# Scores of an attention over half the contraction rows: two 64-row halves of the array over two banks, and fewer semaphore clearings

## Chip, cores and metric

The kernel runs on the 8 cores of one Trainium2 chip. Each core computes 4 of the 32 batch elements and exchanges nothing with the others. The metric is the device time of one execution in microseconds (us), that of the slowest core.

## What is computed

A decoder of two layers on x (32 x 56 tokens x 128 features) with a context of 1500 positions: state-space mixer, cross attention, experts, gated recurrence, a second cross attention, experts. Each adds to x after a layer norm. The change concerns the second cross attention:

```python
proj = concatenate([q, k, v], axis=1) @ Wqkv + bqkv      # q: 56 tokens, k = v = context, 1500
proj = proj.reshape(Bq, -1, 3, 32, 4)                    # 32 heads of 4 features
scores = einsum('bqhd,bkhd->bhqk', qp, kp) / sqrt(4)
scores = where(key_padding_mask | attn_mask, -1e9, scores)
y = einsum('bhqk,bkhd->bqhd', softmax(scores), vp)
return y.reshape(Bq, 56, 128) @ Wo + bo
```

## The kernel before

Everything is kept transposed, features on the partitions, the 4 x 56 = 224 tokens of a core on the free axis. The stages follow one another (`build`), each in a `Region` that owns its semaphores; when a region ends, GpSimd clears them and all engines meet at a barrier (`Region.__exit__`, L28 to L32). Each stage is written out engine by engine, so the order of the lines is the order of the instructions, and semaphores tie the engines together. Nothing is scheduled by a planner.

In the second attention (`cross1`, L1686) the 32 heads are 4 groups of 8. A unit is one batch element and one group, 16 units in all. Its 1500 keys are 12 tiles of 125, taken two at a time: 6 steps per unit, 96 steps in all (`END`), numbered i. Queries and keys are split into bf16 terms, and the products of the terms that matter are summed within one contraction over the 128 partitions. These products are spread over two sides. Side y has the masks and the shift in rows 0 to 63 and two terms in rows 64 to 127. Side x (`k_x`, `s_x`) has four terms of 32 features (8 heads x 4), 32 rows each. In `s_x` each head's queries are kept on its own rows and are zero on the others, so that 8 heads x 56 tokens = 448 columns come out of one matmul.

What a step does on TensorE (the loop over `STEPS`, from L1928):

- pass B (`pass_b`, L1864): the scores of the two key tiles of step i, side x and side y added up in two banks of PSUM (`s_ps`). ScalarE turns them into exponentials (`p`, L2026).
- laying a row (`lay_row`, L1848), once per unit: the row maxima go to row 0 of side y as the shift of the exponential. ScalarE copies them there (`copy_row`, L1997).
- pass A (`pass_a`, L1813): side y alone for a tile pair some nine steps ahead. VectorE takes its running maximum (`maximum`, L2141).
- turning the maxima (`turn`, L1835), once per unit, for VectorE's reduction (`reduce_row`).
- the products (`product`, L1888) of step i - 1 with the values: four matmuls, each into its own strip of 32 partitions.

Pass A ends at step 86, since no tiles are left for it. The lines of pass B:

```python
for side, keys_side, queries in ((0, k_x, s_x), (1, k_y, s_y)):
    if side == 1 and t == 0:
        pe.wait_ge(shift_laid, n + 1)
    for k in range(2):
        at = KP * (2 * t + k)
        mm = nc.tensor.matmul(s_ps[:, 2 * (m % 2) + k, 0:GQ], keys_side[b % len(keys_side)][:, g, at:at + KL],
                              queries[b % len(queries)][:, g, :, :].rearrange("p h s -> p (h s)"),
                              start=(side == 0), stop=(side == 1))
```

Ahead of step 0 the queries are made: four matmuls (`query`), VectorE adds the bias (`live_query`), ScalarE rounds to the first term (L1977), VectorE subtracts (`rest_of_query`), ScalarE and GpSimd make the lower terms, and ScalarE scales them into `s_x` (`prepare_x`, L1991). In the meantime TensorE runs the first six tile pairs of pass A (steps -6 to -1). The rows of side x are loaded by SP (`KeyLoads.load_x`, L1657) from the keys' terms, 16 transfers for each batch element.

## Time and profile before

| | us |
|---|---|
| median of 3 runs | 478.05 (477.24 to 479.55) |
| the profiled execution | 477.58 |
| its span, slowest core (core 5) | 475.8 (cores: 471.2 to 475.8) |
| granted clock of TensorE on that core | 0.967 of full speed |
| TensorE, VectorE, ScalarE, GpSimd busy | 441.0, 322.2, 256.1, 183.4 |
| first and last step of pass B begin | 253.92, 431.44 |

The time of an execution is that of the slowest core, with 1.8 us around its span. Busy times are shares of the span, and TensorE's are those of overlapping records: a matmul counts from its start until its results are written, and the next one starts meanwhile. What it costs is the distance between starts.

### The profile page before, as it was taken

The numbers are of one execution on the slowest core, as the hardware profiler recorded it, in microseconds if no ns is written. First come the engines' busy times: TensorE is split into PE (matmuls) and PEld (weight loads), VectorE is DVE, ScalarE is ACT, GpSimd is POOL, SyncE is SP. The second block draws the span as 40 slices with busy tenths as digits, with TensorE's granted clock in tenths as the row PEclk, the third lists the DMA queues.
The fourth block names the chain that finished last, engine by engine and source line by source line (L and its number), as shares of the span: only waits on it lengthen the run. The fifth ranks groups of instructions, "written<-read, shape, count | busy, mean of one in ns | idle before, by whom it ended". The sixth has DMA issues, their size and how long they took to land. (4 is left out here: it accounts for less than half of the span.)

```text
span 475.8 us, 9047 instructions; the slowest of 8 cores (471.2 to 475.8 us)
## 1 busy us (share of the span) xinstructions
PE 441.0 (93%) x3069; PEld 290.3 (61%) x3069; DVE 322.2 (68%) x703; ACT 256.1 (54%) x512; POOL 183.4 (39%) x340
## 2 busy tenths in 40 slices
PE   8699978999999979987779999999999999997896
PEld 7366655899999868987645333333333333334896
DVE  5577946999999726733595777777677676764542
ACT  4889922334444425644354677777576555552331
POOL 1074400777777612420365796322222222230400
PEclk9889999999999999998777999999999999999899
DMA  7860002333100009638140006761050000000800
GB/s 130 284 174 9 0 34 76 114 115 96 59 3 1 0 1 267 160 77 173 45 107 0 1 10 148 158 150 41 1 131 1 2 1 1 1 2 0 265 2 11
DMA packets 20807, 33.94 MB, mean 71 GB/s; under 512 B 4985, under 2 KB 12590, under 8 KB 20762
## 3 DMA queue, kind: packets, MB, share of 16 engines
q1 hardware_dynamic: 20362, 32.53, 26.0%
q0 software_dynamic: 400, 0.84, 0.9%
q8 instruction: 25, 0.41, 0.3%
q14 instruction: 20, 0.16, 0.1%
HBM read 20.63 MB, written 0.11 MB: 44 GB/s over the span
## 5 line engine op out<-in xcount | busy, mean ns | idle before, releaser
L2152 DVE TENSOR_TENSOR cross_top<-cross_a_ps,cross_top 125x448 bf16<-125x448 f32 x154 | 88.9, 620 | 47.0 <-PE cross_a_ps L1831 47.0
L2026 ACT ACTIVATE cross_p<-cross_s_ps 125x896 f32<-125x896 f32 x96 | 87.5, 913 | 47.8 <-PE cross_s_ps L1882 47.7
L1539 POOL TENSOR_TENSOR cross_ring<-cross_ring,cross_shift 125x224 f32<-125x224 f32 x87 | 63.8, 768 | 28.7 <-ACT cross_shift L1513 16.7
L2094 POOL COPY cross_v<-all_v 125x64 f32<-125x64 f32 x96 | 22.6, 239 | 106.0 <-PE cross_o_ps L1902 104.5
L1481 PE MATMUL cross_o_ps<-cross_ctx_n,cross_ring 125*112 125x129 f32 x384 | 57.1, 276 | 0.7 <-ACT cross_ring L1524 0.6
L1902 PE MATMUL cross_o_ps<-cross_p,cross_v 125*20 125x224 f32 x768 | 55.3, 359 | 1.0 <-ACT cross_p L2026 1.0
L1481 PEld LDWEIGHTS cross_o_ps<-cross_ctx_n,cross_ring 125*112 125x112 f32 x384 | 52.2, 176 | 3.7 <-ACT cross_ring L1524 1.4
L1831 PE MATMUL cross_a_ps<-cross_s_y,keys_k_y 128*128 128x448 bf16 x186 | 52.5, 361 | 1.7 <-DVE cross_top L2152 0.9
L1882 PE MATMUL cross_s_ps<-cross_s_x,all_k_both 128*128 128x448 bf16 x192 | 53.4, 360 | 0.0
L1446 PE MATMUL cross_s_ps<-cross_q,context_ctx_t 128*125 128x224 f32 x192 | 51.5, 358 | 1.5 <-PEq L31 1.5
L1882 PE MATMUL cross_s_ps<-cross_s_y,keys_k_y 128*128 128x448 bf16 x192 | 52.4, 355 | 0.0
L1567 DVE TENSOR_TENSOR cross_top<-cross_top,cross_ring 125x224 f32<-125x224 f32 x88 | 45.0, 511 | 0.1
L1553 DVE SCALAR_TENSOR_TENSOR cross_ring<-cross_mask,cross_s_ps 125x224 f32<-125x224 uint8 x96 | 36.4, 380 | 9.8 <-PE cross_s_ps L1446 9.8
L1524 ACT ACTIVATE cross_ring<-cross_ring 125x224 f32<-125x224 f32 x96 | 33.2, 384 | 17.5 <-POOL cross_ring L1539 14.9
L1902 PEld LDWEIGHTS cross_o_ps<-cross_p,cross_v 125*20 125x20 f32 x768 | 13.3, 97 | 31.5 <-issue 28.8
L1882 PEld LDWEIGHTS cross_s_ps<-cross_s_x,all_k_both 128*128 128x128 bf16 x192 | 11.5, 99 | 33.8 <-issue 27.8
L1446 PEld LDWEIGHTS cross_s_ps<-cross_q,context_ctx_t 128*125 128x125 f32 x192 | 29.0, 188 | 4.6 <-DVE cross_ring L1553 2.5
L1204 POOL TENSOR_TENSOR mamba_outp<-mamba_state,mamba_c 128x456 f32<-128x456 f32 x15 | 17.3, 1154 | 37.5 <-DVE mamba_state L1302 37.3
L1831 PEld LDWEIGHTS cross_a_ps<-cross_s_y,keys_k_y 128*128 128x128 bf16 x186 | 17.2, 99 | 20.7 <-DVE cross_top L2152 3.9
L1882 PEld LDWEIGHTS cross_s_ps<-cross_s_y,keys_k_y 128*128 128x128 bf16 x192 | 18.7, 98 | 17.9 <-ACT cross_s_y L2001 0.8
L87 ACT ACT_TABLE_LOAD x6 | 7.7, 1283 | 28.1 <-PEq L31 27.3
L2149 DVE CAST cross_top<-cross_a_ps 125x448 bf16<-125x448 f32 x32 | 18.5, 619 | 2.8 <-PE cross_a_ps L1831 2.5
(365 smaller groups left out, 756.3 us busy)
## 6 DMA issues: line engine op xcount, KB each, us to landing
experts_w<-in_L_ffn_W SPq DMA_DIRECT2D x8, 512.0 KB, 11.3
cross_ctx_n<-in_ctx_n SPq DMA_DIRECT2D x4, 750.0 KB
all_k_both<-keys_k_hi SPq DMA_DIRECT2D x32, 93.8 KB
all_k_both<-keys_k_mid SPq DMA_DIRECT2D x32, 93.8 KB
cross_mask<-in_mask SPq DMA_DIRECT2D x4, 656.2 KB
keys_k_y<-all_hidden SPq DMA_DIRECT2D x4, 656.2 KB
context_ctx_t<-in_ctx_t SPq DMA_DIRECT2D x3, 750.0 KB, 10.5
experts_gu<-in_L_ffn_gate_up_w SPq DMA_DIRECT2D x4, 512.0 KB
```

Source lines behind the costliest of these rows:

```text
L1446: nc.tensor.matmul(s_ps[m % NS][0:KP, 0:HQ], ctx_t[:, n // 2, t, :], queries(n), start=True, stop=True).then_inc(scores, 1)
L1481: mm = nc.tensor.matmul(sums(n)[:, g, :], ring[:, m % RING, HP * g:HP * g + HP], ctx_n[:, n // 2, t, :], start=False, stop=(t == KT - 1 an ...
L1524: nc.scalar.activation(ring[:, i % RING, :], ring[:, i % RING, :], ACT.Exp).then_inc(exped, 1)
L1539: nc.gpsimd.tensor_tensor(ring[:, m % RING, :], ring[:, m % RING, :], shift[m // KT % 2][:, :], ALU.add).then_inc(shifted_p, 1)
L1553: nc.vector.scalar_tensor_tensor(out=ring[:, m % RING, :], in0=mask[:, b % 3, t, first:first + HQ], scalar=-BIG, in1=s_ps[m % NS][0:KP, 0: ...
L1567: nc.vector.tensor_tensor(top[n % 2][:, :], top[n % 2][:, :], ring[:, m % RING, :], ALU.max).then_inc(maxed, 1)
L1831: nc.tensor.matmul(a_banks(m)[:, k, 0:GQ], k_y[b % 3][:, g, at:at + KL], s_y[b % 3][:, g, :, :].rearrange("p h s -> p (h s)"), start=True, ...
L1882: mm = nc.tensor.matmul(s_ps[:, 2 * (m % 2) + k, 0:GQ], keys_side[b % len(keys_side)][:, g, at:at + KL], queries[b % len(queries)][:, g, : ...
L1902: mm = nc.tensor.matmul(o_ps[32 * j:32 * j + (DH + 1) * HT, 0:HT * S], v_1[:, m % NV, HT * j:HT * j + HT, :].rearrange("p h c -> p (h c)") ...
L2026: nc.scalar.activation(p[m % NP][:, :, :], s_ps[0:KP, 2 * (m % 2):2 * (m % 2) + 2, 0:GQ], ACT.Exp)\
L2094: nc.gpsimd.tensor_copy(v_1[:, m % NV, :, 0:DH].rearrange("p (k h) c -> p k h c", k=2), keys.v[:, b, 2 * t:2 * t + 2, 32 * g:32 * g + 32] ...
L2152: nc.vector.tensor_tensor(top[n % 2][:, k, :], bank, top[n % 2][:, k, :], ALU.max)\
```

## The change

1. Side x is stored with the four terms of a feature next to each other: row 4c + term in place of 32 term + c (`load_x`, and the query weights `w_x`, bias and masks alike). So rows 0 to 63 hold heads 0 to 3 of the group, rows 64 to 127 heads 4 to 7, and `s_x` has 4 x 56 columns in place of 8 x 56, as each half of the rows has its own four heads.
2. Pass B starts with side y. Side x follows in two rounds of two matmuls with 64 rows and 224 columns. In the first, the lower rows write bank 0 and the upper rows bank 1; in the second it is the other way round. A semaphore, `half_x`, is waited for between them. Between the rounds stands pass A's matmul for bank 0, or, from step 87, the products of step i - 1. Pass A's matmul for bank 1 follows the second round.
3. Laying a row moves from behind pass B to ahead of it.
4. The queries of x and y are made apart. Those of y, only over 64 rows, no longer pass through ScalarE. The subtractions go to GpSimd.
5. Regions can hand their semaphores to an outer one: the stages gru, cross1, experts1 and the one around the keys clear nothing at their end and have no barrier there.

```diff
     def __exit__(self, *a):
         if self.sems:
             self.nc.clear_and_free_semaphores(self.sems)
             self.nc.all_engine_barrier()
...
     def sem(self, name):
-        self.sems.append(self.nc.alloc_semaphore(f"{self.name}_{name}"))
-        return self.sems[-1]
+        owner = self.outer or self
+        owner.sems.append(self.nc.alloc_semaphore(f"{self.name}_{name}"))
+        return owner.sems[-1]
...
-        for first, part in ((0, keys.hi), (32, keys.hi), (64, keys.mid), (96, keys.mid)):
+        for term, part in enumerate((keys.hi, keys.hi, keys.mid, keys.mid)):
             for g in range(G):
-                sp.dma_start(self.k_x[b % 2][first:first + 32, g, 0:S2], part[32 * g:32 * g + 32, b, :])\
+                sp.dma_start(self.k_x[b % 2][term:128:4, g, 0:S2], part[32 * g:32 * g + 32, b, :])\
                     .then_inc(self.k_x_in[b], 16)
...
-                def pass_a(m):
+                def pass_a(m, sides=(0, 1)):
...
-                    for k in range(2):
+                    for k in sides:
...
-                def pass_b(m):
+                def pass_b(m, between):
...
-                        pe.wait_ge(prep_x, HG * (b + 1))
+                        pe.wait_ge(prep_x, HT * (b + 1))
...
-                    for side, keys_side, queries in ((0, k_x, s_x), (1, k_y, s_y)):
-                        if side == 1 and t == 0:
-                            pe.wait_ge(shift_laid, n + 1)
-                        for k in range(2):
-                            at = KP * (2 * t + k)
-                            mm = nc.tensor.matmul(s_ps[:, 2 * (m % 2) + k, 0:GQ],
-                                                  keys_side[b % len(keys_side)][:, g, at:at + KL],
-                                                  queries[b % len(queries)][:, g, :, :].rearrange("p h s -> p (h s)"),
-                                                  start=(side == 0), stop=(side == 1))
+                    if t == 0:
+                        pe.wait_ge(shift_laid, n + 1)
+                    for k in range(2):
+                        at = KP * (2 * t + k)
+                        nc.tensor.matmul(s_ps[:, 2 * (m % 2) + k, 0:GQ], k_y[b % 3][:, g, at:at + KL],
+                                         s_y[b % 3][:, g, :, :].rearrange("p h s -> p (h s)"),
+                                         start=True, stop=False)
+                    for turned_round in range(2):
+
+                        if turned_round:
+                            between()
+                            pe.wait_ge(half_x, 2 * m + 2)
+                        for half in range(2):
+                            k = (half + turned_round) % 2
+                            at, rows = KP * (2 * t + k), slice(64 * half, 64 * half + 64)
+                            cols = slice(HT * S * half, HT * S * half + HT * S)
+                            mm = nc.tensor.matmul(s_ps[:, 2 * (m % 2) + k, cols], k_x[b % 2][rows, g, at:at + KL],
+                                                  s_x[b % 2][rows, g, :, :].rearrange("p h s -> p (h s)"),
+                                                  start=False, stop=(turned_round == 1))
+                            if turned_round == 0:
+                                mm.then_inc(half_x, 1)
                     mm.then_inc(scores, 1)
...
-                    if 0 <= i < END:
-                        pass_b(i)
                     if i > 0 and laying(i) is not None:
                         lay_row(laying(i))
-                    for m in ahead if i < 0 else ahead[0:1]:
+                    if 0 <= i < END and ahead:
+                        pass_b(i, lambda: pass_a(ahead[0], (0,)))
+                        pass_a(ahead[0], (1,))
+                    elif 0 <= i < END:
+                        pass_b(i, lambda: product(i - 1))
+                    for m in ahead if i < 0 else ():
                         pass_a(m)
...
-                    if 1 <= i <= END:
+                    if 1 <= i <= END and (ahead or i == END):
                         product(i - 1)
...
+                for n, (a, b) in enumerate(HALVES):
+                    pool.wait_ge(q_high, b)
+                    nc.gpsimd.tensor_tensor(q_rest[:, a:b, :], q_rest[:, a:b, :], q_1[:, a:b, :], ALU.subtract)\
+                        .then_inc(q_left, 1)
                 for n, (a, b) in enumerate(HALVES):
                     pool.wait_ge(q_mid, n + 1)
-                    nc.gpsimd.tensor_tensor(q_x[32:64, a:b, :], q_rest[32:64, a:b, :], q_2[32:64, a:b, :],
-                                            ALU.subtract).then_inc(q_low, 1)
+                    nc.gpsimd.tensor_tensor(q_x[:, a:b, :], q_rest[:, a:b, :], q_2[:, a:b, :], ALU.subtract)\
+                        .then_inc(q_low, 1)
...
+                def live_y(g):
+                    dve.wait_ge(qy_ready, (1, 3, 3, 4)[g])
+                    nc.vector.scalar_tensor_tensor(out=q_y[64:128, g, :], in0=qy_ps[g], scalar=bias_y[64:128, g:g + 1],
+                                                   in1=live_half[64:128, :], op0=ALU.add, op1=ALU.mult)\
+                        .then_inc(qy_live, 1)
```

How the instructions stand on TensorE, steps 3 to 5 of the second attention (`s_x` with `all_k_both` is side x, `s_y` with `keys_k_y` side y, `cross_a_ps` pass A, `cross_turner` with `cross_top` the turning, with `cross_row` the laying, `cross_v` the products). Before, from the turning of unit 1 on:

```order
L1844 MATMUL cross_den_ps<-cross_turner,cross_top 112x125 x4
L1902 MATMUL cross_o_ps<-cross_p,cross_v 20x224 x4
L1882 MATMUL cross_s_ps<-cross_s_x,all_k_both 128x448 x2
L1882 MATMUL cross_s_ps<-cross_s_y,keys_k_y 128x448 x2
L1831 MATMUL cross_a_ps<-cross_s_y,keys_k_y 128x448 x2
L1902 MATMUL cross_o_ps<-cross_p,cross_v 20x224 x4
L1882 MATMUL cross_s_ps<-cross_s_x,all_k_both 128x448 x2
L1882 MATMUL cross_s_ps<-cross_s_y,keys_k_y 128x448 x2
L1852 MATMUL cross_den_ps<-cross_turner,cross_row 1x112 x4
L1831 MATMUL cross_a_ps<-cross_s_y,keys_k_y 128x448 x2
L1902 MATMUL cross_o_ps<-cross_p,cross_v 20x224 x4
```

And in the changed kernel, from the same place:

```order
L1859 MATMUL cross_den_ps<-cross_turner,cross_top 112x125 x4
L1929 MATMUL cross_o_ps<-cross_p,cross_v 20x224 x4
L1896 MATMUL cross_s_ps<-cross_s_y,keys_k_y 128x448 x2
L1908 MATMUL cross_s_ps<-cross_s_x,all_k_both 128x224 x2
L1845 MATMUL cross_a_ps<-cross_s_y,keys_k_y 128x448
L1908 MATMUL cross_s_ps<-cross_s_x,all_k_both 128x224 x2
L1845 MATMUL cross_a_ps<-cross_s_y,keys_k_y 128x448
L1929 MATMUL cross_o_ps<-cross_p,cross_v 20x224 x4
L1867 MATMUL cross_den_ps<-cross_turner,cross_row 1x112 x4
L1896 MATMUL cross_s_ps<-cross_s_y,keys_k_y 128x448 x2
L1908 MATMUL cross_s_ps<-cross_s_x,all_k_both 128x224 x2
L1845 MATMUL cross_a_ps<-cross_s_y,keys_k_y 128x448
```

Where one group of full matmuls stood in a step, there are now five groups, and the laying stands between the products and side y.

The last steps of the attention on TensorE, without pass A, before (L1917 is a matmul of the denominators):

```order
L1882 MATMUL cross_s_ps<-cross_s_x,all_k_both 128x448 x2
L1882 MATMUL cross_s_ps<-cross_s_y,keys_k_y 128x448 x2
L1902 MATMUL cross_o_ps<-cross_p,cross_v 20x224 x4
L1882 MATMUL cross_s_ps<-cross_s_x,all_k_both 128x448 x2
L1882 MATMUL cross_s_ps<-cross_s_y,keys_k_y 128x448 x2
L1902 MATMUL cross_o_ps<-cross_p,cross_v 20x224 x4
L1917 MATMUL cross_a_ps<-cross_sums,cross_spread 128x56
```

And in the changed kernel:

```order
L1896 MATMUL cross_s_ps<-cross_s_y,keys_k_y 128x448 x2
L1908 MATMUL cross_s_ps<-cross_s_x,all_k_both 128x224 x2
L1929 MATMUL cross_o_ps<-cross_p,cross_v 20x224 x4
L1908 MATMUL cross_s_ps<-cross_s_x,all_k_both 128x224 x2
L1896 MATMUL cross_s_ps<-cross_s_y,keys_k_y 128x448 x2
L1908 MATMUL cross_s_ps<-cross_s_x,all_k_both 128x224 x2
L1929 MATMUL cross_o_ps<-cross_p,cross_v 20x224 x4
L1908 MATMUL cross_s_ps<-cross_s_x,all_k_both 128x224 x2
L1944 MATMUL cross_a_ps<-cross_sums,cross_spread 128x56
```

The products have moved in between the two rounds, so that the second round of step i now follows the products of step i - 1.

## Rows read from the trace of the kernel before

**Rows 1.** The page: span, and TensorE's busy time, share and instructions.
```profile
span 475.8 us, 9047 instructions; the slowest of 8 cores (471.2 to 475.8 us)
...
PE 441.0 (93%) x3069; PEld 290.3 (61%) x3069; DVE 322.2 (68%) x703; ACT 256.1 (54%) x512; POOL 183.4 (39%) x340
```
**Rows 2.** Stretches: length, busy us (instructions) by engine, granted clock, DMA share, GB/s.
```profile
230.00:254.00 24.00, 19.84 (x79) 13.90 (x80) 15.07 (x33) 11.22 (x23) 11.82 (x21) 0.70 0.32 75
254.00:290.00 36.00, 35.33 (x273) 13.13 (x273) 25.27 (x45) 24.49 (x42) 26.20 (x47) 0.96 0.10 24
...
330.00:370.00 40.00, 40.00 (x337) 15.49 (x336) 28.66 (x51) 25.95 (x39) 8.80 (x31) 1.00 0.17 40
```
**Rows 3.** Timeline, steps 41 to 43: start, length, engine, line, names, shape, count [idle].
```profile
332.93 0.54 PE L1882 MATMUL cross_s_ps<-cross_s_y,keys_k_y 128*128 128x448 bf16 x2
...
333.41 0.36 PE L1852 MATMUL cross_den_ps<-cross_turner,cross_row 112*1 112x112 bf16 x4
...
333.70 0.55 PE L1831 MATMUL cross_a_ps<-cross_s_y,keys_k_y 128*128 128x448 bf16 x2
...
334.69 0.55 PE L1882 MATMUL cross_s_ps<-cross_s_x,all_k_both 128*128 128x448 bf16 x2
...
335.07 0.54 PE L1882 MATMUL cross_s_ps<-cross_s_y,keys_k_y 128*128 128x448 bf16 x2
...
335.45 0.54 PE L1831 MATMUL cross_a_ps<-cross_s_y,keys_k_y 128*128 128x448 bf16 x2
335.71 0.92 ACT L2026 ACTIVATE cross_p<-cross_s_ps 125x896 f32<-125x896 f32 x1 [0.52 <-PE cross_s_ps L1882]
...
335.93 0.58 PE L1902 MATMUL cross_o_ps<-cross_p,cross_v 125*20 125x224 f32 x8
336.43 0.55 PE L1882 MATMUL cross_s_ps<-cross_s_x,all_k_both 128*128 128x448 bf16 x2
```
**Rows 4.** Timeline, step 2, and a place in the first stage with 64 rows.
```profile
258.18 0.54 PE L1831 MATMUL cross_a_ps<-cross_s_y,keys_k_y 128*128 128x448 bf16 x2
...
258.65 0.27 PE L1896 MATMUL cross_o_ps<-cross_zero 1*128 1x224 bf16 x1
258.85 0.57 PE L1902 MATMUL cross_o_ps<-cross_p,cross_v 125*20 125x224 f32 x8
...
15.10 0.55 PE L1057 MATMUL mamba_dec_ps<-mamba_low,mamba_w_dt 64*128 64x228 f32 x2
15.58 0.63 PE L1050 MATMUL mamba_bc_ps<-mamba_xc,mamba_w_bc 128*96 128x228 f32 x2
```
**Rows 5.** Timeline, a query's first rounding, and steps 0 to 3.
```profile
238.43 0.39 ACT L1977 ACTIVATE cross_part<-cross_rest 128x224 bf16<-128x224 f32 x1 [2.29 <-DVE cross_rest L2122]
...
253.92 0.93 PE L1882 MATMUL cross_s_ps<-cross_s_x,all_k_both 128*128 128x448 bf16 x2
254.03 0.53 ACT L2001 ACTIVATE cross_s_y<-cross_den_ps 1x448 bf16<-1x448 f32 x1 [3.29 <-PE cross_den_ps L1852]
...
254.64 0.95 PE L1882 MATMUL cross_s_ps<-cross_s_y,keys_k_y 128*128 128x448 bf16 x2
...
256.69 0.89 PE L1831 MATMUL cross_a_ps<-cross_s_y,keys_k_y 128*128 128x448 bf16 x2 [0.35 <-DVE cross_top L2152]
...
261.73 0.36 PE L1831 MATMUL cross_a_ps<-cross_s_y,keys_k_y 128*128 128x448 bf16 x1 [0.17 <-DVE cross_top L2152]
```
**Rows 6.** Timeline, the start of step 87, and the last exponentials and products.
```profile
417.62 0.56 PE L1882 MATMUL cross_s_ps<-cross_s_x,all_k_both 128*128 128x448 bf16 x2
...
430.84 0.92 ACT L2026 ACTIVATE cross_p<-cross_s_ps 125x896 f32<-125x896 f32 x1 [0.45 <-PE cross_s_ps L1882]
...
433.52 0.58 PE L1902 MATMUL cross_o_ps<-cross_p,cross_v 125*20 125x224 f32 x8 [0.65 <-ACT cross_p L2026]
```
**Rows 7.** Line 31, SP's part in a clearing: ns min/median/max, first and last start.
```profile
L31 SPq DRAIN  x9: 7/7/7, 66.2 to 475.1; - x9
...
L31 SPq EVENT_SEMAPHORE  x9: 17/17/17, 66.8 to 475.7; - x9
```

193 lines of the change are left out of this document (100 added, 93 removed).

## The prediction

> **What bounds the kernel now.** I read the page first. The profiled core spans 475.8 us, and TensorE is busy for 93% of it [rows 1]. The table of stretches then places the second attention, which is all that the change rewrites [rows 2]: in 254 to 290 us TensorE is busy for 35.33 of 36, and in 330 to 370 us it is busy for 40.00 of 40.00 us at clock 1.00, with VectorE at 28.66. Ahead of it, in 230 to 254 us, the granted clock is 0.70 (the lower level, 1.2 GHz, for part of the time) and the queries are prepared. Busy is not streaming, so the third view is the timeline of one step [rows 3]. The starts of its groups show a fixed period: side x of the scores at 334.69, side y at 335.07, pass A at 335.45, the products at 335.93, the next x at 336.43. That is 0.38 + 0.38 + 0.48 + 0.50 = 1.74 us, and nothing is waited for. ScalarE idles 0.52 ahead of its exponential, VectorE has slack. So **TensorE's own stream is the bound** for steps 4 to 86, and each nanosecond put into a step or taken from it counts.
>
> Within the step, two matmuls of 448 columns take 0.38. Pass A takes 0.48 until the products start, and the products' eight records take 0.50: two batches of 0.19, and 0.12 for the offsets of the four strips and the way back. So **a change of the array's shape costs 0.10 to 0.12 us** (full array to four column strips and back). Is that so for rows, too? [Rows 4] say yes: two full matmuls at 258.18 need 0.38, and the one-row matmul L1896 starts at 258.65 (0.09 later than it could); it streams 224 columns (0.095), and the strips start at 258.85 (0.105 later). At 15.10 two matmuls over 64 rows (228 fp32 columns, 0.19 each) are followed at 15.58 by one over 128 rows: again 0.10. The laying of a row at 333.41 sits between y and pass A: 333.70 - 332.93 = 0.77 against 0.38, so 0.39, of which 4 x 0.05 are its own matmuls and 0.2 two changes [rows 3].
>
> **The change part by part.**
>
> *Scores, steps 0 to 86.* Removed: two x matmuls of 448 columns, 0.38. Added: two rounds, each of two 224-column matmuls on the two 64-row halves. If the halves run side by side, as the strips of the products do, a round is 0.095 plus one offset, 0.10; both 0.20. But the order is now y, round, pass A bank 0, round, pass A bank 1, products: six changes of shape where there were two. Four more at 0.105 (about the mean of the five gaps above: 0.10, 0.12, 0.09, 0.105, 0.10) are 0.42. Net: -0.38 + 0.20 + 0.42 = **+0.24 us a step**. For the 83 steps 4 to 86: **+19.9**. With a change at 0.09 to 0.12 (the least and the most of the rows above) it is +0.18 to +0.30 a step, 15 to 25 us.
>
> A page bears on just this. *TensorEngine Tiling (Array Packing)*, section Key Properties, in the Trainium skill, says that going to another tiling mode drains the array, while another tile of the same mode does not. By that rule every one of the four changes is paid, and the sum stays as it is; that the bf16 64-row pairs pay it, no row of this trace shows directly.
>
> *The wait half_x.* A round started at T has its results at T + 0.27 (the duration of L1896, which has as many columns) [rows 4], and TensorE resumes 0.08 after another engine's release (copy ending at 254.56, y at 254.64 [rows 5]): T + 0.35. The pass A matmul between runs from T + 0.20 to T + 0.39, and the next change lasts to T + 0.49. So I take nothing for the wait. Without that cover it would be some 0.15. Queued behind it are the second round, pass A's bank 1 and the products; ScalarE waits for the second round.
>
> *Laying a row.* It moves behind the products. Both use strips 32 columns wide, so its two changes go: -0.2 for the 14 layings in steps 5 to 83, **-2.8**; zero if strips of another kind count as a change.
>
> *Steps 0 to 3.* Pass B now starts with y, which must wait for the copied row. Before, x at 253.92 (0.72, at the lower clock) lay under lay and copy [rows 5]. Now that cover is empty, and the same work comes later, as rounds and changes at half clock: about +0.6. Steps 1 to 3 pay 0.24 each, less what idle time swallows (0.35 and 0.17 before, waits for VectorE [rows 5]): together **+1.1**, between +0.3 and +2.
>
> *Steps 87 to 95.* No pass A is left, so the products of step i-1 stand between the rounds of step i. Then a chain closes: products 0.40, change 0.10, round to its results 0.27, release 0.08, exponential 0.92 [rows 6], release 0.08: 1.85 us a step. Nine of those and the 0.7 until the first products, 17.4, and about 0.4 for taking out a finished unit, against 433.52 - 417.62 = 15.9 now [rows 6]: **+1.9**, between 0.5 and 4.
>
> *Preparing the queries.* y's query no longer passes through ScalarE before the first pass A; that hop is 0.39 [rows 5]. VectorE's list up to the first row maximum has as many operations as before, and it sets the pace. I take **-0.3** (-0.6 to +0.5). The subtractions of the terms all go to GpSimd, over all 128 rows; s_x needs four ScalarE scalings in place of eight. They lie beside VectorE's maxima, and pass B starts only at 254. If GpSimd came late, the first pass A of unit 1 would wait for `other_rows`.
>
> *Loads.* Side x has the same 16 transfers per batch element and the same bytes, with rows four apart; they are issued tens of us ahead. Two more small loads cost SP some 0.8 us ahead of a load first needed at step 15. Nothing; without that lead, their own length.
>
> *Clearings.* Four of nine go (after gru, cross1, keys, experts1), each on every engine's path. One lasts from 475.1 to 475.7 on SP [rows 7]: 0.6, so **-2.4**; the last one clears more, at worst +0.5.
>
> Sum: 19.9 - 2.8 + 1.1 + 1.9 - 0.3 - 2.4 = **+17.4 us**. The profiled execution took 477.58 us (span plus 1.8), 0.5 under the median of 478.05. 477.6 + 17.4 = **495.0 us**. With every bound at its lower or upper end together it would be 487 or 507; as they hardly fall together, the forecast's own range is 489 to 504.
>
> **The rivals.**
>
> *Half-array changes are free* (faster). The mechanism: between a full matmul and a 64-row one the array goes on without a gap, in the 87 steps with pass A. Then a step is 0.18 shorter. 83 x 0.18 = 14.9; layings 2.8, preparation 0.3, clearings 2.4, against some +1.4 in the last steps (their chain, with fewer changes): -19.0, **459 us**. VectorE, at 28.66 of 40, would still not bind. It decides from 0.045 a change downwards (0.18 / 4). For it: no bf16 64-row pair is in the trace. Against it: each change of rows that is there, fp32 with 64 and bf16 with 1, costs 0.09 to 0.10.
> The same page, section Theoretical Speedup, promises up to 2x for a contraction of 64 rows or fewer, with no price for changing; taken alone it means this rival.
>
> *The halves don't overlap.* A round is 0.19, not 0.10: +0.18 for 96 steps, +17: **512 us**. For it: only column strips overlap in the trace, with 20 columns of weights each, while each half loads 128. Against it: the eight records of a step's products, of 0.19 of streaming each, are through in 0.58 [rows 3], so strips do overlap fully.
>
> *The wait is uncovered.* If the second round's weight load, held by half_x, comes late by 0.10 to 0.15 a step: +9 to 14, **about 507 us**. Against it: the 0.14 of spare worked out above.
>
> *A change at half price* (0.05) would leave +0.02 a step, and with the other terms the time near 477.
>
> **How the numbers follow.** Forecast 0.65; halves serial 0.10; wait uncovered 0.08; free changes 0.13; half price or something else 0.04. Leaving out the last two, the range is 488 to 513 us. Within 0.5% (2.4 us, about what a measurement of this kernel can tell from no change) lies most of the last case: 0.03. Faster 0.14, slower 0.83.
>
> **What would show it.** In the profile after: a regular step of 1.98 to 2.0 us between starts of y, with TensorE still without waits; a round starting 0.29 after the start of the full matmul ahead of it; the two matmuls of a round starting within 0.02 of each other; a laying that adds 0.2; the last nine steps 1.85 each; five clearings. A step of 1.57 would make the prediction wrong from the ground up. A step of 2.15 with 0.09 between the halves, or an idle TensorE ahead of the second round, would put the miss in the second or third rival. A granted clock under 1.00 in the middle stretch would be a cause I have not priced; the longer gaps make it possible.

## The result and the profile after

The changed kernel takes **500.88 us** (median of 4 runs, 498.29 to 529.03) against 478.8 us for the kernel before, run on the same chip in the same rounds. The ratio is 1.043, with an interval from 1.0388 to 1.0472: about 20.6 us more; the longest run was a disturbed one, which the comparison leaves out. The spans of the two profiles differ by 23.6, since the expert stage ahead of the recurrence takes 35.2 us in some executions (the profile of before among them) and 37 us or more in others (that of after, 40.0 on its slowest core). Variants of the kernel before show 37.8 too, and variants of the changed one 35.2, so the kernel doesn't decide it; the stages below are therefore compared one by one, and kernels by their ratios. I had forecast 495.0 us, in a range from 488 to 513.

The page of the profile after, whose lines answer to [rows 1]:

```profile
span 499.4 us, 9383 instructions; the slowest of 8 cores (494.6 to 499.4 us)
...
PE 460.7 (92%) x3265; PEld 294.7 (59%) x3265; DVE 321.2 (64%) x702; ACT 250.4 (50%) x492; POOL 183.9 (37%) x341
```

TensorE has 196 matmuls more and 19.7 us more of busy time, although half of x's matmuls now run beside the other half. The table of stretches, for the places of [rows 2] in the new program (from the end of the recurrence, steps 0 and on, and a stretch in the middle):

```profile
235.00:259.00 24.00, 19.01 (x86) 12.67 (x86) 14.97 (x33) 8.49 (x18) 12.26 (x22) 0.79 0.34 75
259.00:295.00 36.00, 35.61 (x293) 12.69 (x292) 24.67 (x44) 23.49 (x39) 26.09 (x47) 1.00 0.10 27
335.00:375.00 40.00, 40.00 (x338) 14.13 (x335) 25.09 (x45) 21.73 (x31) 9.05 (x31) 1.00 0.15 40
```

In the middle, TensorE is still busy for 40.00 of 40.00 us at clock 1.00, while VectorE and ScalarE have lost work per microsecond: 28.66 became 25.09, and 25.95 became 21.73. So the steps became longer by TensorE's own stream, without a wait. The timeline of TensorE there shows how; it answers to [rows 3]:

```profile
340.63 0.57 PE L1929 MATMUL cross_o_ps<-cross_p,cross_v 125*20 125x224 f32 x8
341.13 0.55 PE L1896 MATMUL cross_s_ps<-cross_s_y,keys_k_y 128*128 128x448 bf16 x2
341.62 0.27 PE L1908 MATMUL cross_s_ps<-cross_s_x,all_k_both 64*128 64x224 bf16 x2
341.82 0.36 PE L1845 MATMUL cross_a_ps<-cross_s_y,keys_k_y 128*128 128x448 bf16 x1
342.12 0.27 PE L1908 MATMUL cross_s_ps<-cross_s_x,all_k_both 64*128 64x224 bf16 x2
342.32 0.36 PE L1845 MATMUL cross_a_ps<-cross_s_y,keys_k_y 128*128 128x448 bf16 x1
342.62 0.58 PE L1929 MATMUL cross_o_ps<-cross_p,cross_v 125*20 125x224 f32 x8
343.01 0.36 PE L1867 MATMUL cross_den_ps<-cross_turner,cross_row 112*1 112x112 bf16 x4
343.30 0.55 PE L1896 MATMUL cross_s_ps<-cross_s_y,keys_k_y 128*128 128x448 bf16 x2
```

From products to products, 340.63 to 342.62, a step takes 1.99 us (1.988 in the raw starts; 1.747 before). Both matmuls of a round, which carry 224 columns each, fit in 0.27 (the duration of one of them; their raw starts are 3 ns apart), so they run together. A full matmul of 448 columns takes 0.19 (two in 0.38), yet from the full matmul at 341.82 to the round at 342.12 it is 0.30, and from the round at 342.12 to the full matmul at 342.32 it is 0.20 where the round itself streams for 0.10. In each crossing some 0.10 is the change of shape. Nothing stands between products and the laying at 343.01: 0.39 after the products' start, which is the products' own time. The laying then takes 0.29 to the next y, 0.18 more than a step without it.

Where the 20.6 us are, by stages. The marks are the starts of the products and the ends of the stages, and the values the medians over the eight cores, which agree to 0.05 us in the stages between products. The forecast's steps 0 and 1 lie partly ahead of product 0, so its first two rows are to be read together:

| stage | before | after | difference | predicted |
|---|---|---|---|---|
| preparation: end of the recurrence to product 0 | 25.87 | 27.10 | +1.2 (of it -0.5 a clearing) | -0.3, clearing -0.6 |
| product 0 to 4 | 8.63 | 9.05 | +0.4 | +1.1 |
| product 4 to 85 | 149.65 | 166.26 | **+16.6** | +17.1 (19.9 - 2.8) |
| product 85 to 95 | 16.40 | 19.65 | **+3.2** | +1.9 |
| clearing after the attention | 1.67 | 0.54 | -1.1 | -1.2 |
| last update of x to the end | 3.87 | 4.31 | +0.4 | -0.6 |
| sum | | | +20.7 | +17.4 |

The sum leaves out what differs from core to core. From product 95 to the attention's update of x, every core before takes 4.75 us. After, four cores take the same, the slowest of this profile among them, and the other four 6.2 to 6.4: there the granted clock is at the lower level for 3.4 us (0.50 on core 0, from 455.3 to 458.7 us), just behind the attention's last steps. Of the other profiles only that of kernel 5 below shows this. So that 20.7 comes so near to the ratio's 20.6 is in part luck.

### The profile page after: what moved, and what is told of

Read it like the earlier page. It is cut to its first block and busy times, and to the rows that moved or that the text cites. A ratio compares the mean times of both kernels' runs of the same rounds, so it can differ in the third digit from the quotient of the medians.

```text
span 499.4 us, 9383 instructions; the slowest of 8 cores (494.6 to 499.4 us)
## 1 busy us (share of the span) xinstructions
PE 460.7 (92%) x3265; PEld 294.7 (59%) x3265; DVE 321.2 (64%) x702; ACT 250.4 (50%) x492; POOL 183.9 (37%) x341
## 5 line engine op out<-in xcount | busy, mean ns | idle before, releaser
L1845 PE MATMUL cross_a_ps<-cross_s_y,keys_k_y 128*128 128x448 bf16 x186 | 68.0, 370 | 0.4 <-DVE cross_top L2184 0.4
L1908 PE MATMUL cross_s_ps<-cross_s_x,all_k_both 64*128 64x224 bf16 x384 | 51.9, 267 | 0.0
L1908 PEld LDWEIGHTS cross_s_ps<-cross_s_x,all_k_both 64*128 64x128 bf16 x384 | 18.5, 93 | 56.2 <-issue 38.1
L1525 ACT ACTIVATE cross_ring<-cross_ring 125x224 f32<-125x224 f32 x96 | 33.1, 384 | 17.4 <-POOL cross_ring L1540 14.8
L1896 PEld LDWEIGHTS cross_s_ps<-cross_s_y,keys_k_y 128*128 128x128 bf16 x192 | 11.4, 98 | 29.3 <-issue 26.7
```

The costliest lines, as they stand in the source:

```text
L1525: nc.scalar.activation(ring[:, i % RING, :], ring[:, i % RING, :], ACT.Exp).then_inc(exped, 1)
L1845: nc.tensor.matmul(a_banks(m)[:, k, 0:GQ], k_y[b % 3][:, g, at:at + KL], s_y[b % 3][:, g, :, :].rearrange("p h s -> p (h s)"), start=True, ...
L1896: nc.tensor.matmul(s_ps[:, 2 * (m % 2) + k, 0:GQ], k_y[b % 3][:, g, at:at + KL], s_y[b % 3][:, g, :, :].rearrange("p h s -> p (h s)"), sta ...
L1908: mm = nc.tensor.matmul(s_ps[:, 2 * (m % 2) + k, cols], k_x[b % 2][rows, g, at:at + KL], s_x[b % 2][rows, g, :, :].rearrange("p h s -> p ( ...
```

## Experiments

Twelve kernels, in three sets (1 to 4; 5, 6, 7 and 9; 8 and 10 to 12); the kernels of a set ran on one chip, and each set had its own runs of the kernel before.

**1. The order without the halves (order_full).** The kernel before, but with the order of the changed one: y, x bank 0, pass A bank 0, x bank 1, pass A bank 1, products, and the laying behind the products; all in the full array.

```diff
-                    for side, keys_side, queries in ((0, k_x, s_x), (1, k_y, s_y)):
+                    for side, keys_side, queries in ((0, k_y, s_y), (1, k_x, s_x)):
...
                         for k in range(2):
+                            if side == 1 and k == 1:
+                                between()
```

> The kernel before, with side x still over all 128 rows (448 columns), but in the order of the change: y, x of bank 0, pass A bank 0, x of bank 1, pass A bank 1, products; the laying ahead of pass B, and the products between the two x matmuls from step 87 on. Theory (each change of the array's shape costs 0.105 us, the order nothing): a regular step stays at 1.75 us, as it has two changes as before; a laying adds 0.2 in place of 0.39; in all -2 us, less what the last nine steps lose to their longer chain (+2 to +3): about 478 us. Rival (the fine interleaving of scores and pass A is what costs, through VectorE or PSUM): the step comes near the 1.99 us of the changed kernel, about 498 us.

Measured: ratio 1.0064 (1.0028 to 1.01), 483.84 us where the kernel before took 479.89. The regular step is 1.747 us, the same to the nanosecond as before; TensorE's timeline:

```profile
340.40 0.55 PE L1884 MATMUL cross_s_ps<-cross_s_y,keys_k_y 128*128 128x448 bf16 x2
340.79 0.35 PE L1884 MATMUL cross_s_ps<-cross_s_x,all_k_both 128*128 128x448 bf16 x1
340.98 0.35 PE L1831 MATMUL cross_a_ps<-cross_s_y,keys_k_y 128*128 128x448 bf16 x1
341.17 0.35 PE L1884 MATMUL cross_s_ps<-cross_s_x,all_k_both 128*128 128x448 bf16 x1
341.36 0.35 PE L1831 MATMUL cross_a_ps<-cross_s_y,keys_k_y 128*128 128x448 bf16 x1
341.64 0.57 PE L1904 MATMUL cross_o_ps<-cross_p,cross_v 125*20 125x224 f32 x8
```

From y to the last tile every full matmul starts 0.19 after the one ahead. Mixing the order costs nothing, so all of 1.988 - 1.747 = 0.241 us a step is the halves' doing: -0.38 for two full matmuls, +0.20 for two rounds, and 0.42 for four changes of shape, 0.105 each. Product 4 to 85 takes 146.89 (-2.8, nearly all of it the laying, which alone gives -2.5 in kernel 2). Its slowness is mostly in the tail: product 85 to 95 takes 20.23, 3.8 more than before, 2.03 a step where no tile of maxima is left. I had expected some +2 to +3 there. Another 0.95 lies ahead of product 0 (26.82 against 25.87), where y of step 0 has to wait for the copied row and then runs at the lower clock (0.70 us from it to the first x).

**2. The laying alone (lay_ahead).** The kernel before, with one piece moved:

```diff
+                    if i > 0 and laying(i) is not None:
+                        lay_row(laying(i))
                     if 0 <= i < END:
                         pass_b(i)
-                    if i > 0 and laying(i) is not None:
-                        lay_row(laying(i))
```

> The kernel before with one edit: the row is laid ahead of pass B in place of behind it. Theory (products and laying use strips of one shape, so two changes of shape go): each of 14 layings adds 0.18 to 0.20 us and no longer 0.39, in all -2.8 us, 475.5 us. Rival (TensorE then waits for VectorE's reduced row, as the laying comes 0.75 us earlier in its step): the gain is eaten, 478 to 480 us, and the trace shows TensorE idle ahead of the laying.

Measured: ratio 0.9942 (0.9909 to 0.9975), 2.8 us less. Product 4 to 85 went from 149.65 to 147.14, so 2.5 us for 14 layings, 0.18 each; another 0.4 lies ahead of product 4 and behind product 85. From the laying to the next x it is 0.30 in its timeline, and none of the products' 0.39 ahead of it is a gap:

```profile
335.26 0.57 PE L1902 MATMUL cross_o_ps<-cross_p,cross_v 125*20 125x224 f32 x8
335.65 0.36 PE L1852 MATMUL cross_den_ps<-cross_turner,cross_row 112*1 112x112 bf16 x4
335.95 0.55 PE L1882 MATMUL cross_s_ps<-cross_s_x,all_k_both 128*128 128x448 bf16 x2
```

**3. The clearings alone (clear_only).** The kernel before with the new ownership of the semaphores, and nothing else.

```diff
     def sem(self, name):
-        self.sems.append(self.nc.alloc_semaphore(f"{self.name}_{name}"))
-        return self.sems[-1]
+        owner = self.outer or self
+        owner.sems.append(self.nc.alloc_semaphore(f"{self.name}_{name}"))
+        return owner.sems[-1]
```

> The kernel before with one edit: gru, cross1, experts1 and the region of the keys leave their semaphores to the outermost region. By the prediction -2.4 us. By the trace of the changed kernel -0.5 after gru, -1.1 after cross1, -0.6 after experts1 and +1.0 in the last clearing, which has more to clear: -1.2 us, about 477 us.

Measured: ratio 0.9988 (0.9955 to 1.0021): not to be told from no change. In its trace the recurrence ends 0.30 ahead of the next stage's first matmul (0.83 before), and the attention 0.55 (1.67 before, two clearings). From the last update of x to the end, where one clearing of 0.6 is gone, it still takes 3.92 (3.87 before), so that one's gain is given back there. By its stages this is -1.6 us, which lies within the ratio's interval and isn't shown by it. SP's part in the clearings of the changed kernel, which answers to [rows 7]:

```profile
L32 SPq DRAIN  x5: 7/7/7, 66.3 to 498.0; - x5
...
L32 SPq EVENT_SEMAPHORE  x5: 17/17/17, 66.9 to 499.3; - x5
```

Five are left, and the last one, which now clears the semaphores of four stages more, lasts from 498.0 to 499.3, 1.3 us where it was 0.6.

**4. The wait without its cover (no_cover).** The changed kernel with both rounds together and the work that stood between them behind the second.

```diff
                         if turned_round:
-                            between()
                             pe.wait_ge(half_x, 2 * m + 2)
...
                     mm.then_inc(scores, 1)
+                    between()
```

> The changed kernel with the work between the two rounds moved behind the second: y, round, wait, round, pass A of both banks, products. A step has four changes of shape in place of six (-0.21 us), and the wait is uncovered: the first round's results come 0.27 after its start and the release 0.05 to 0.1 later, where 0.10 would do without the wait (+0.22 to 0.27). Theory: 2.00 to 2.05 us a step, about 500 to 504 us in all. If changes of shape were cheap and the price of the change lay in the wait, the step would lengthen to 2.2 or more; if the wait cost nothing at all, 1.78 us and 480 us.

Measured: ratio 1.045 (1.0385 to 1.0514), a regular step of 2.039 us. In its timeline the four matmuls of the rounds take 0.57 to the next full matmul:

```profile
341.22 0.63 PE L1907 MATMUL cross_s_ps<-cross_s_x,all_k_both 64*128 64x224 bf16 x4
341.79 0.55 PE L1845 MATMUL cross_a_ps<-cross_s_y,keys_k_y 128*128 128x448 bf16 x2
```

Two rounds are 0.20 and one change 0.105, which leaves 0.26 for the bare wait. The raw starts show it directly: the second round begins 0.36 behind the first, where a round takes 0.10. Two changes fewer and 0.26 more is 1.988 - 0.21 + 0.26 = 2.04, as measured. Between steps 4 and 85 that loses 4.0 us (170.28), but in the tail it gains 2.0 (17.61). In the changed kernel the second round begins 0.50 behind the first (341.62 to 342.12), later than the 0.36 that the wait asks for, and its gaps around a round are 0.10 and no more: the wait is covered.

**5. Two changes of shape fewer (three).** The changed kernel with pass A ahead of the first round and the products of the step before between the rounds.

```diff
+                    if tile is not None:
+                        pass_a(tile)
                     for turned_round in range(2):
...
-                        pass_b(i, lambda: pass_a(ahead[0], (0,)))
-                        pass_a(ahead[0], (1,))
+                        pass_b(i, lambda: product(i - 1) if i else None, ahead[0])
```

> The changed kernel with both maxima's matmuls ahead of the first round and the products of the step before between the two rounds, so 4 changes of array shape in a step where it has 6. If the price lies in the changes of shape, two fewer of them give a step of 1.988 - 0.21 = 1.78 us, and steps 4 to 85 take 166.3 - 17 = 149, near the 149.7 of the kernel before: about 484 us in all. If the price lies in the 64-row matmuls themselves or in the wait between the rounds, the step stays at 1.99 and the time at 501. A third way it could go: the products now stand 1.1 us after the scores of their step, an exponential takes 0.92 us and a signal some 0.2, so a stall of up to 0.1 us may show at the products.

Measured: ratio 1.0333 (1.0304 to 1.0361), and a regular step of 1.943, not 1.78: my number fell. Its timeline shows why. First ScalarE:

```profile
352.33 0.92 ACT L2060 ACTIVATE cross_p<-cross_s_ps 125x896 f32<-125x896 f32 x1 [0.67 <-PE cross_s_ps L1910]
354.27 0.92 ACT L2060 ACTIVATE cross_p<-cross_s_ps 125x896 f32<-125x896 f32 x1 [1.02 <-PE cross_s_ps L1910]
```

and TensorE in the same 2 us:

```profile
352.22 0.55 PE L1896 MATMUL cross_s_ps<-cross_s_y,keys_k_y 128*128 128x448 bf16 x2
352.61 0.54 PE L1845 MATMUL cross_a_ps<-cross_s_y,keys_k_y 128*128 128x448 bf16 x2
353.08 0.27 PE L1910 MATMUL cross_s_ps<-cross_s_x,all_k_both 64*128 64x224 bf16 x2
353.39 0.57 PE L1931 MATMUL cross_o_ps<-cross_p,cross_v 125*20 125x224 f32 x8
353.90 0.27 PE L1910 MATMUL cross_s_ps<-cross_s_x,all_k_both 64*128 64x224 bf16 x2
```

The exponential ends at 352.33 + 0.92 = 353.25, the products that read it start at 353.39, the second round follows them, and the next exponential starts at 354.27: a ring of 0.92 + 0.14 + 0.88 = 1.94 us. It is the very chain that I had worked out for the tail, now in every step. TensorE stands ahead of the products: 0.31 us after the first round in the step shown, where 0.20 would do, and by the sum some 0.16 in the regular steps. The list of waits shows little of it (3.5 us in all); it is the period that gives the ring away. What the two changes are worth, this kernel doesn't show; whether the price lies in the changes or in the 64-row matmuls themselves is left to kernel 9.

**6. The tail (after_tail).** The changed kernel, with nothing between the rounds from step 87 on.

```diff
                     elif 0 <= i < END:
-                        pass_b(i, lambda: product(i - 1))
+                        pass_b(i, lambda: None)
...
-                    if 1 <= i <= END and (ahead or i == END):
+                    if 1 <= i <= END:
```

> The changed kernel, but from step 87 on the products of the step before stand behind the second round, as they do in all earlier steps, and not between the rounds. The chain of those steps (scores, exponential, products) loses the products' 0.4 us and two changes of shape and gains the bare wait of 0.26 us: the stretch from product 85 to product 95 takes 17.6 us where it took 19.65, and the time falls by 2 us, to about 499. If the tail is bound by something else than what stands between scores and scores, it stays at 19.6.

Measured: product 85 to 95 in 17.72 us against 19.65, with the other stages between products as in the changed kernel, so 1.9 us. The ratio is 1.0393 (1.0358 to 1.0428); 495.73 us, where the kernel before took 477.36. The products' place between the rounds closed the ring, and that is 1.9 of the tail's 3.2 us.

**7. The preparation's wait (after_prep).** In the trace after, TensorE stands still during the preparation. Ahead of the spare matmuls (L85), which keep its clock, it waits for the last row of y's queries, since these matmuls write into that row's bank. VectorE makes that row at 249.30, behind another row and the maxima of two tile pairs:

```profile
245.98 0.54 PE L1845 MATMUL cross_s_ps<-cross_s_y,keys_k_y 128*128 128x448 bf16 x2
...
249.30 0.46 DVE L2159 SCALAR_TENSOR_TENSOR all_q_y<-cross_s_ps,cross_bias_y,cross_live_half 64x224 bf16<-64x224 f32 x1
...
249.81 0.87 PE L85 MATMUL cross_s_ps<-all_ones 128*128 128x128 f32 x4 [3.29 <-DVE all_q_y L2159]
...
250.47 0.95 PE L1845 MATMUL cross_a_ps<-cross_s_y,keys_k_y 128*128 128x448 bf16 x2
...
251.09 1.16 DVE L2184 TENSOR_TENSOR cross_top<-cross_a_ps,cross_top 125x448 bf16<-125x448 f32 x2 [1.34 <-PE cross_a_ps L1845]
```

Then VectorE, which sets the pace, waits 1.34 us for the tile that TensorE hadn't begun. The edit waits, and starts the spare matmuls, one step later:

```diff
-                        if i == 3 - ST:
+                        if i == 4 - ST:
                             pe.wait_ge(qy_live, G)
-                        if i >= 3 - ST:
+                        if i >= 4 - ST:
                             norm.keep_clock(s_ps[:, 0, :], 2)
```

> The changed kernel, but TensorE waits for the last of the y side's query rows, and begins to fill its idle time with spare matmuls, one preparation step later. If the 3.3 us that it stood still there set back the maxima (at the lower clock) and all behind them, the stretch from the end of the recurrence to the first product is shorter by 1 to 1.5 us and so is the time. If the chain of the query's parts through ScalarE and GpSimd sets the end of the preparation, nothing moves by more than 0.3 us.

Measured: ratio 1.0513 (1.0487 to 1.0539), no gain but a loss against the changed kernel's 1.043 (1.0388 to 1.0472). The first merge of the maxima did come earlier on all cores: it begins 17.0 to 17.9 us after the recurrence's end instead of 18.8 to 19.7. But then they part. On four cores the first product comes 24.9 to 25.6 us after that end (26.7 to 27.9 in the changed kernel); on the other four it is 27.1 to 30.1, and steps 0 to 3 take 10.4 to 10.9 instead of 9.05. Since a slower core decides the time, the gain is gone. The stretches of core 0:

```profile
246.00:252.00 6.00, 4.94 (x37) 3.36 (x36) 3.19 (x7) 1.63 (x4) 3.47 (x4) 0.96 0.01 3
252.00:256.00 4.00, 3.95 (x30) 1.42 (x34) 2.72 (x5) 1.90 (x4) 1.27 (x3) 1.00 0.00 0
```

and of core 1, in the same run:

```profile
246.00:252.00 6.00, 5.04 (x23) 4.28 (x23) 5.23 (x10) 1.26 (x4) 3.66 (x10) 0.50 0.06 14
252.00:256.00 4.00, 3.29 (x17) 2.58 (x17) 0.00 (x0) 0.68 (x2) 3.36 (x4) 0.50 0.01 2
```

Core 1 has a granted clock of 0.50 (1.2 GHz) all through 246 to 256 us, and on to 266, core 0 of 0.96 to 1.00. Core 1 is 3.5 us behind in the program, which doesn't explain it: on both, TensorE stood still for 1.80 us ahead of the same spare matmuls (until 243.15 on core 0 and 246.96 on core 1), and both ran at 0.50 from there, core 0 for only 3.4 us.

**8. The preparation without the wait (prep_bank).** The first two spare matmuls go to a bank that is free by then, so they need not wait for y's last row.

```diff
                         if i == 3 - ST:
+                            pe.wait_ge(qx_live, 2)
+                            norm.keep_clock(s_ps[:, 1, :], 2)
+                        if i == 4 - ST:
                             pe.wait_ge(qy_live, G)
-                        if i >= 3 - ST:
+                        if i >= 4 - ST:
                             norm.keep_clock(s_ps[:, 0, :], 2)
```

> The changed kernel, but the first two spare matmuls of the preparation go to another bank, which the x side's query rows have left by then, so TensorE need not wait for the last y row before them. Where the later start of the spare matmuls had taken 1.6 to 2 us off the preparation on four cores and put the others at the lower clock, this keeps the clock: the stretch from the end of the recurrence to the first product falls from 26.7 to 27.9 us to about 25 to 26 on all cores, and the time by 1.5 to 2 us, to about 499. If the clock falls all the same, it is no faster than the changed kernel.

Measured: ratio 1.0505 (1.0473 to 1.0538); this theory fell too. The merge again begins at 17.0 to 17.9, but this time only two cores reach the first product after 25.5 us, while the others need 27 to 30, with steps 0 to 3 at 10.4 to 10.9. On core 4 the eight spare matmuls of 251 us ran at half speed (1.14 us on core 3, with the same instructions):

```profile
245.74 1.22 PE L85 MATMUL cross_s_ps<-all_ones 128*128 128x128 f32 x4 [1.80 <-DVE all_q_y L2162]
...
251.20 2.05 PE L85 MATMUL cross_s_ps<-all_ones 128*128 128x128 f32 x8
```

A wait of 1.80 us for y's last row was left, as in kernel 7. What makes a core keep the lower clock, when its neighbour with the same instructions comes back, these runs don't settle.

**9. Two steps share the changes (paired).** Two steps are taken together: y of the first, a tile of maxima, y of the second; the first rounds of both, the second rounds of both; the other tile; the products of the two steps before. That is four changes of shape in two steps instead of twelve.

```diff
+                def two_steps(i):
+                    ahead = tiles(i) + tiles(i + 1)
+                    half_y(i)
+                    for m in ahead[0:1]:
+                        pass_a(m)
+                    half_y(i + 1)
+                    if reducing(i) is not None:
+                        lay_row(reducing(i))
+                    for turned_round in range(2):
+                        round_x(i, turned_round)
+                        round_x(i + 1, turned_round)
+                    for m in ahead[1:]:
+                        pass_a(m)
+                    for m in (i - 2, i - 1):
+                        if m >= 0:
+                            product(m)
```

> Two steps share one stretch in 64-row halves: scores in the full array, the maxima's tile, scores; first rounds of both steps, second rounds of both; the other tile of maxima; the products of the two steps before. 4 changes of shape in two steps where the changed kernel has 12. By the price of a change: 2 x 1.988 - 8 x 0.105 = 3.14 us for two steps, and about 0.16 us more since the wait between the rounds now has only 0.1 us of work before it (0.26 uncovered where it stood bare): 3.2 to 3.3 us, 1.60 to 1.65 a step. Laying the row is placed ahead of the rounds, so the scalar engine copies it while it has nothing else. Steps 4 to 85 should then take 131 to 136 us (149.7 in the kernel before), and the whole 466 to 471 us. Rival: with scores of two steps delivered together, the exponentials (0.92 us each, one after the other) or the maxima (1.16 us a tile) decide, and two steps take 3.6 us or more; then 478 us or more.

Measured: ratio 0.9776 (0.974 to 0.9812), **467.25 us**, 10 us faster than the kernel before. A pair takes 3.27 us. Product 4 to 85 takes 138.42, a little more than expected: I had left out the turning of a row (0.26) and the laying (0.29), once in three pairs. The tail takes 14.28 (16.40 before). Since the products now come two steps later, part of this is moved to the front (product 4 stands 38.1 us behind the recurrence's end, 34.5 before); the whole attention, from that end to its update of x, takes 195.6 where it took 205.3. Its timeline:

```profile
341.89 0.55 PE L1896 MATMUL cross_s_ps<-cross_s_y,keys_k_y 128*128 128x448 bf16 x2
342.28 0.54 PE L1845 MATMUL cross_a_ps<-cross_s_y,keys_k_y 128*128 128x448 bf16 x2
342.66 0.54 PE L1896 MATMUL cross_s_ps<-cross_s_y,keys_k_y 128*128 128x448 bf16 x2
343.13 0.73 PE L1909 MATMUL cross_s_ps<-cross_s_x,all_k_both 64*128 64x224 bf16 x8
343.79 0.55 PE L1845 MATMUL cross_a_ps<-cross_s_y,keys_k_y 128*128 128x448 bf16 x2
344.27 0.95 PE L1950 MATMUL cross_o_ps<-cross_p,cross_v 125*20 125x224 f32 x16
345.16 0.55 PE L1896 MATMUL cross_s_ps<-cross_s_y,keys_k_y 128*128 128x448 bf16 x2
```

The eight matmuls at 343.13 are four rounds. In their raw starts a round that follows another of the same kind begins 0.106 behind it, which is its own streaming. So a 64-row matmul costs nothing extra while the shape stays, and the price lies in entering and leaving it. The first of the second rounds begins 0.361 behind the first round of its step, the same as without cover: 0.16 of the wait is left bare here.

**10. The same pairs in the full array (paired_full).** Is the gain the halves' or the pairs'? The kernel before, taken in the same pairs and with the laying at the same place, with x's side in four full matmuls in place of the eight half ones.

> The kernel before (full-array x side, its own preparation and clearings) with its steps taken in pairs in the same order as the paired kernel: scores of the y side, a tile of maxima, scores; x side of both steps by four full matmuls; the other tile; the products of the two steps before. Two changes of shape a pair. From the rows: 12 full matmuls x 0.189 = 2.27, products 0.80, two changes 0.21: 3.28 us a pair, where the pair with halves took 3.27. If that sum holds, halving the contraction is worth nothing even where it is paid for once in two steps: steps 4 to 85 take 138.5 +- 1 us as with halves, and the whole some 464 to 467. If halves are worth more than the sum says, this kernel is slower than the paired one by over 2 us (its middle 141 or more).

Measured: ratio 0.9818 (0.979 to 0.9847), 468.96 us. A pair takes 3.26 us, product 4 to 85 139.02, the tail 13.93:

```profile
341.03 0.54 PE L1882 MATMUL cross_s_ps<-cross_s_y,keys_k_y 128*128 128x448 bf16 x2
341.41 0.92 PE L1882 MATMUL cross_s_ps<-cross_s_x,all_k_both 128*128 128x448 bf16 x4
342.16 0.54 PE L1831 MATMUL cross_a_ps<-cross_s_y,keys_k_y 128*128 128x448 bf16 x2
342.63 0.95 PE L1921 MATMUL cross_o_ps<-cross_p,cross_v 125*20 125x224 f32 x16
343.52 0.55 PE L1882 MATMUL cross_s_ps<-cross_s_y,keys_k_y 128*128 128x448 bf16 x2
```

From the second y to the tile behind x's side it is 342.16 - 341.03 = 1.13 us here and 343.79 - 342.66 = 1.13 with halves: four full matmuls cost as much as four rounds, two changes and what is bare of the wait. The gain comes from the products' two changes being shared by two steps; the halves bring next to nothing (0.6 us in the middle, and 0.3 us lost in the tail). What else kernel 9 is ahead by is mostly the clearings, of which kernel 10 has all nine (-1.2 us by the table).

**11 and 12. More room (paired_full_four, paired_all).** Four buffers instead of three for the exponentials' results in paired_full; and in paired those four with prep_bank's edit.

```diff
-    NP, NV = 3, 6
+    NP, NV = 4, 6
```

> paired_full with four buffers for the exponentials' results in place of three, since in the pairs the second exponential of a pair was seen to wait 0.2 us for the products that still read its buffer. TensorE is busy all through the pairs, so 0 to 1 us less than paired_full; if the exponentials rule some pairs, up to 2 us less.

> paired with that preparation and four buffers for the exponentials' results: the sum of the two, 1.5 to 2.5 us below paired's 467.3, so about 465, if the preparation's stall was worth what prep_bank shows; 467 if the buffers and the bank bring nothing.

Measured: ratios 0.9826 (0.9792 to 0.9861) and 0.9828 (0.9789 to 0.9867). Product 4 to 85 takes 138.90 and 138.55, as without the buffers, so a buffer's wait of 0.2 us on ScalarE was never TensorE's. prep_bank's edit brought nothing here either. Kernel 9, the plain pair with halves, stays the fastest, though kernel 10's interval overlaps with its own.

## Why the prediction was right

Point by point, by its own steps.

- **The bound.** Right: TensorE's stream sets the steps, before and after; in 335 to 375 us it is busy for 40.00 of 40.00, at clock 1.00.
- **Four changes at 0.105.** Right, and it carried the result. The step was forecast at 1.98 to 2.0 and is 1.988; order_full shows that none of the 0.241 comes from the order. That the price is the change and not the 64-row matmul, the rounds of kernel 9 show (0.106 from one to the next). By the Trainium skill (*TensorEngine Tiling (Array Packing)*, Key Properties) a change of mode drains the array: the trace agrees in that each change has a gap of 0.10 us, in either direction. The up to 2x of the Trainium skill (*TensorEngine Tiling (Array Packing)*, Theoretical Speedup) for a dimension of 64 or less came true for the matmuls (two rounds in 0.20 where two full ones took 0.38) and not for the step.
- **The halves overlap.** Right: a round's two matmuls lie within one duration of 0.27, 3 ns apart in their raw starts, and the two rounds account for no more than 0.20.
- **The wait is covered.** Right, and the bare wait is worth 0.26 us, more than the 0.15 that the prediction gave for a missing cover.
- **Laying a row.** Right: -2.8 forecast for 14 layings at 0.2, and -2.5 measured for them by its own kernel, at 0.18.
- **Steps 0 to 3: mis-sized.** +0.4 instead of +1.1 (+0.3 from the first laying to product 4): they ran at full clock. The work that was to come at half clock came later, when the clock was back: from the first y to the first round it is 0.47 with a change of shape in it, where order_full, at the lower clock, needs 0.70 for the two y matmuls alone.
- **Steps 87 to 95: mis-sized.** Forecast +1.9, measured +3.2. The mechanism, the ring through the products, was right, and after_tail takes 1.9 us of it out again. One turn of it is 1.94 us, not 1.85: the release of the products after an exponential takes 0.14 where I put 0.08, and the way from the products' start over the round to the next exponential 0.88 for 0.85. The 0.14 stood in the trace before: the last exponential ends at 432.46 + 0.92 = 433.38, and the last products [rows 6] start at 433.52. Nine times 0.09 are 0.8 us; the rest is in the steps in which a unit is taken out and denominators are made, which take 1.0 us over the ring where I put 0.4.

```profile
432.46 0.92 ACT L2026 ACTIVATE cross_p<-cross_s_ps 125x896 f32<-125x896 f32 x1 [0.70 <-PE cross_s_ps L1882]
```

- **Preparing the queries: the step that failed.** Forecast -0.3 with at most +0.5, measured +1.7 without the clearing. I followed y's data to the first maxima and took VectorE's list as the pace, but not the wait on y's last row, ahead of the spare matmuls on TensorE. It stands in the change, and what is queued behind it are the tiles that VectorE then waits for (1.34 us). With that wait one step later (kernel 7) the first merge of the maxima came 1.9 us earlier; that this became no gain was the clock's doing. By the forecast's own border, the first laying, the miss is larger: 20.5 us before and 21.9 after, although a clearing of 0.5 is gone.
- **Clearings: mis-sized.** Forecast -2.4, measured -1.2 by the stages. Four are gone, 2.25 us with the experts' at 0.6, but the last one grew by 0.7, against the +0.5 at worst, and the way to it from the last update by 0.3. What made that way longer is open: in clear_only the same stretch grew by less (3.92 against 4.31), and its time is no lower than can be told.
- **Loads.** Right: TensorE waits for no DMA within the attention.

So three terms missed, by +1.3, +2.0 and +1.2 us, and two by -0.7 and -0.5, which makes 20.7 where the sum had 17.4. The -0.5 is mostly a matter of borders: product 4 to 85 holds 81 of the forecast's 83 steps. The largest term held by its mechanism; the others held only in that their misses stayed small beside it, and the preparation had the wrong sign. The forecast of 495.0 also started from 477.6, where the kernel before took 478.8 in the comparison.

The rivals fall by rows: free changes would have given a step of 1.57, serial halves 2.15, changes at half price 1.77. An uncovered wait would show as an idle TensorE ahead of the second round, of which L1908 shows none in its 384 matmuls, while the same matmuls of no_cover (L1907, with the wait bare) show 8.7 us:

```profile
L1908 PE MATMUL cross_s_ps<-cross_s_x,all_k_both 64*128 64x224 bf16 x384 | 51.9, 267 | 0.0
...
L1907 PE MATMUL cross_s_ps<-cross_s_x,all_k_both 64*128 64x224 bf16 x384 | 52.3, 269 | 8.7
```

## What to carry to other kernels

Count changes of the array's shape as instructions with a price (0.105 us each here, the time of a 250-column matmul at full clock) before splitting a matmul into tiles. A split that saves 0.09 us a matmul must stay in its shape for several matmuls to pay (the two changes cost 0.21, which only the third matmul earns back; kernel 9 splits four at a time, and the bare 0.16 of the wait took what was left); better, first look for the changes that are there already, and let more than one step share them, which here gained 2% in the full array as well. When work is placed between two parts of a result to cover a wait, ask who waits for the second part: where that engine feeds the covering work, the two form a ring, and its period shows in the trace, not in the list of waits.

## What the runs showed of the hardware

- A change of shape costs 0.10 to 0.11 us from the full array to 64-row halves and back (341.82 to 342.12 for a full matmul of 0.19), as it does to column strips; a round behind a round costs nothing extra (0.106 between starts). Going from strips 20 columns wide to matmuls of a single column (products to laying) costs nothing: a laying adds 0.18 us there and 0.39 between full matmuls.
- A matmul's own result, waited for by TensorE itself, costs 0.26 us when nothing stands between (no_cover: 0.36 between the rounds' starts instead of 0.10).
- Cores with the same instructions, in the same execution (after_prep), came out of the same idle time of 1.80 us at the lower clock and kept it for different times: 3.4 us on core 0, and until 266 us, some 20 us, on core 1, whose first product then came 4.6 us later.
